# Folding the ALiBi slopes into the queries' sums of squares on VectorE, in a fused attention and mixture-of-experts kernel

**Trace summary.** The page is one execution under the profiler, slowest core; times in us unless marked ns, Lnnn a source line. Parts: engine busy times, 40 slices in busy tenths (PEclk is TensorE's granted clock), DMA queues, the critical chain, the costliest instruction groups (busy, mean ns, idle before and its releaser), DMA issues.

```text
span 520.1 us, 11688 instructions
## 1 busy us (share of the span) xinstructions
PE 427.0 (82%) x2793; PEld 307.0 (59%) x2793; DVE 381.3 (73%) x1401; ACT 358.6 (69%) x1091; POOL 325.0 (62%) x492
## 2 busy tenths in 40 slices
PE   0557243999998889988997997999899799889986
PEld 0555122677776657656665774766577566657663
DVE  3854613656562888798888988888788889889884
ACT  1334124566665969978896996798599788869864
POOL 2285778940001689588867968876795888678140
PEclk9855657899999989999999999899899999999999
DMA  7940111222221000001000000000100000010010
GB/s 218 349 146 32 45 40 57 61 73 78 81 67 42 1 1 23 2 11 32 1 0 25 16 0 20 20 0 0 30 10 0 20 20 0 0 35 5 2 42 11
DMA packets 28159, 21.04 MB, mean 40 GB/s; under 512 B 3512, under 2 KB 25312, under 8 KB 28000
## 3 DMA queue, kind: packets, MB, share of 16 engines
q1 hardware_dynamic: 25264, 16.46, 10.7%
q0 software_dynamic: 2048, 4.20, 2.7%
q10 hardware_dynamic: 816, 0.03, 0.1%
HBM read 12.41 MB, written 8.26 MB: 40 GB/s over the span
## 4 chain that ended last, share of the span: by engine, by line
PE 52%; DVE 15%; issue 11%; POOL 7%; ACT 7%; DMA 5%; SPq 1%; DVEq 1%; ACTq 0%; POOLq 0%
PE bank L1062 7%; PE bank L920 6%; POOL slot_x L404 6%; PE bank L1053 6%; PE bank L921 5%; PE bank L922 5%; PE bank L1043 5%; PE bank L1008 5%; DVE arena_b L875 4%; PE bank L1130 3%; PE bank L1076 3%; DMA arena_b<-slot_x 3%; ACT arena_b L646 3%; DVE arena_b L835 2%; DMA arena_b<-in_L_ffn_wu_dram 2%
## 5 line engine op out<-in xcount | busy, mean ns | idle before, releaser
L646 ACT ACTIVATE arena_b<-arena_b,nmx 128x130 f32<-128x130 f32 (+1 forms) x256 | 114.6, 455 | 23.9 <-DVE nmx L875 19.8
L875 DVE CUSTOM_DVE_ANT_0 arena_b<-bank,bias 128x130 f32<-128x130 f32 (+1 forms) x256 | 81.0, 354 | 26.9 <-ACT arena_b L646 12.6
L859 DVE TENSOR_SCALAR arena_b<-arena_b,rden 128x130 f32<-128x130 f32 (+1 forms) x256 | 93.7, 411 | 4.5
L417 POOL TENSOR_TENSOR rpow<-ssm,mhalf 128x8 f32<-128x8 f32 x32 | 52.7, 1648 | 40.7 <-DVE ssm L846 40.6
L1062 PE MATMUL bank<-arena_a 64*128 64x130 f32 (+1 forms) x512 | 60.2, 354 | 21.7 <-DVE nmx L875 20.9
L430 POOL TENSOR_TENSOR arena_b<-arena_b,rnorm 128x512 f32<-128x512 f32 x64 | 66.7, 1043 | 8.4 <-POOL rnorm L420 3.2
L1053 PE MATMUL bank<-ident,arena_b 128*128 128x128 f32 x384 | 67.4, 285 | 5.5 <-DVE arena_b L859 5.4
L584 ACT ACTIVATE arena_b<-bank 128x512 f32<-128x512 f32 x64 | 38.3, 599 | 32.2 <-PE bank L922 30.9
L1053 PEld LDWEIGHTS bank<-ident,arena_b 128*128 128x128 f32 x384 | 43.9, 141 | 25.0 <-DVE arena_b L859 12.6
L842 DVE TENSOR_REDUCE ssq<-arena_b 128x8 f32<-128x512 f32 x64 | 43.5, 680 | 17.2 <-ACT arena_b L584 17.0
L414 POOL TENSOR_TENSOR rnorm<-ssm,mhalf 128x8 f32<-128x8 f32 x32 | 52.7, 1648 | 2.3 <-DVE ssm L846 2.1
(11 more groups left out here) (202 smaller groups left out, 1034.5 us busy)
## 6 DMA issues: line engine op xcount, KB each, us to landing
slot_x<-probT SPq DMA_DIRECT2D x3, 832.0 KB, 9.8
arena_b<-slot_x SPq DMA_DIRECT2D x39, 64.0 KB, 1.9
slot_y<-arena_b SPq DMA_DIRECT2D x39, 64.0 KB, 1.5
arena_b<-in_L_ffn_wd_dram SPq DMA_DIRECT2D x1, 1024.0 KB, 9.9
arena_b<-in_L_attn_Wkv_dram SPq DMA_DIRECT2D x1, 1024.0 KB, 8.7
arena_b<-in_L_attn_x_dram SPq DMA_DIRECT2D x8, 128.0 KB, 2.1
out_dram<-arena_b SPq DMA_DIRECT2D x8, 128.0 KB, 1.8
arena_b<-in_L_attn_Wq_dram SPq DMA_DIRECT2D x1, 512.0 KB, 6.4
```

What stands on the lines that cost most here:

```text
L417: gp.tensor_tensor(rpow[:, j, :], ssm[:, j, :], mhalf[:, 0:HEADS // 2], ALU.pow).then_inc(g.pw, 1)
L646: sc.activation(prob[:, h % 4, c], sim[h % 2][:, c], ACT.Exp, scale=-1.0, bias=nmx[:, h % HEADS, t:t + 1], accum_out=den[:, h % HEADS, t:t ...
L859: ve.tensor_scalar(pr, pr, rden[:, h % HEADS, t:t + 1], None, ALU.mult).then_inc(g.pn, 1)
L875: ve.tensor_tensor_reduce(out=sim[h % 2][:, c], in0=bank[h % 2][:, c], in1=bias[:, c], scale=-SLOPES[h], scalar=3e38, op0=ALU.add, op1=ALU ...
```

**Old kernel.**

- time, median of 3: 521.77 us (521.53 to 573.03)
- profiled execution: time, span: 521.88 us, 520.1 us
- busy: PE, DVE, ACT, POOL: 82%, 73%, 69%, 62%
- power for queries, POOL L417, x32: 1.648 us each
- multiplication by 1/slope, POOL L420, x32: 0.210 us each
- power for keys, POOL L414, x32: 1.648 us each
- multiplication of the block, POOL L430, x64: 1.043 us each
- maximum, DVE L846, x64: 0.172 us median, 0.981 us longest
- normalisation of probabilities, DVE L859, x256: 0.348 us median, 1.186 us longest
- the chain that ended last: PE 52%, DVE 15%, issue 11%, POOL 7%

**Task.**

```python
q = (xn @ Wq)          # per head
q = _l2norm(q) * q_scale
k = _l2norm(k) * k_scale
sim = jnp.einsum('bhid,bhjd->bhij', q, k) * SCALE
irow = jnp.arange(j - n, j)
jcol = jnp.arange(j)
bias = -jnp.abs(jcol[None, :] - irow[:, None]).astype(sim.dtype)
slopes = jnp.asarray(_alibi_slopes(h))[:, None, None]   # 2 ** (-(h + 1) / 2)
sim = sim + slopes * bias
```

**Modification.** For queries the sum of squares is multiplied by slope squared in the same VectorE instruction that takes the maximum; GpSimd's power of that product is already 1/(slope * norm), so its multiplication, with the semaphore between the two, goes. Keys are unchanged.

```diff
--- before.py
+++ after.py
@@ -73,7 +73,7 @@
         slot = sb("slot", [P, NT, TOPK], I32)
         tile_expert = sb("tile_expert", [P, SLOT_TILES], I32)
         mhalf = sb("mhalf", [P, 64])
-        rslope = sb("rslope", [P, HEADS])
+        slope2 = sb("slope2", [P, HEADS])
         g_col, b_col = sb("g_col", [P, 1]), sb("b_col", [P, 1])
 
 
@@ -138,7 +138,7 @@
         den = sb("den", [P, HEADS, TB])
         rden = sb("rden", [P, HEADS, TB])
         ssq = [sb(f"ssq{i}", [P, HEADS // 2]) for i in range(2)]
-        ssm, rpow, rnorm = (sb(n, [P, 8, HEADS // 2]) for n in ("ssm", "rpow", "rnorm"))
+        ssm, rnorm = (sb(n, [P, 8, HEADS // 2]) for n in ("ssm", "rnorm"))
         xs_late = [sb(f"xs_late{i}", [P, SEQ], F32R) for i in range(2)]
         slot_now = sb("slot_now", [P, TB, TOPK], I32)
         w_now = sb("w_now", [P, TB, TOPK])
@@ -195,7 +195,7 @@
 
             "m_xps", "m_xhi", "m_xlo", "m_gups", "m_th", "m_ga", "m_h", "m_hps", "m_hT", "m_yps", "m_yev",
 
-            "xhi", "xlo", "late_hi", "late_lo", "ksq", "red", "ssm_ready", "pw", "r_ready", "kqn",
+            "xhi", "xlo", "late_hi", "late_lo", "ksq", "red", "ssm_ready", "r_ready", "kqn",
             "sh_th", "sh_a", "sh_h", "sh_hi", "sh_lo", "shd",
             "sps", "ttr", "exp", "rd", "pn", "ptps", "ptev_a", "ptev_d", "pvd", "oev", "oread",
             "pnc", "pn_hi", "pn_lo", "yev", "zc", "fin", "stored", "res_in", "gath", "passed", "now",
@@ -367,7 +367,7 @@
             gp.memset(one8[:], 1.0).then_inc(g.poolc, 1)
             gp.memset(nvT, 0.0).then_inc(g.poolc, 1)
             for h in range(HEADS):
-                gp.memset(rslope[:, h:h + 1], 1.0 / SLOPES[h]).then_inc(g.poolc, 1)
+                gp.memset(slope2[:, h:h + 1], 2.0 ** -(h + 1)).then_inc(g.poolc, 1)
             gp.iota(iota_e[:], [[1, E]], base=0, channel_multiplier=0, allow_small_or_imprecise_dtypes=True).then_inc(g.poolc, 1)
             gp.iota(iota_s[:], [[1, SLOT_TILES]], base=0, channel_multiplier=0, allow_small_or_imprecise_dtypes=True).then_inc(g.poolc, 1)
 
@@ -410,15 +410,7 @@
                     j = nth(c, w, t)
                     nb = b + 1
                     pool.wait_ge(g.ssm_ready, 8 * nb + j + 1)
-                    if w == 0:
-                        gp.tensor_tensor(rnorm[:, j, :], ssm[:, j, :], mhalf[:, 0:HEADS // 2],
-                                         ALU.pow).then_inc(g.r_ready, 1)
-                    else:
-                        gp.tensor_tensor(rpow[:, j, :], ssm[:, j, :], mhalf[:, 0:HEADS // 2],
-                                         ALU.pow).then_inc(g.pw, 1)
-                        pool.wait_ge(g.pw, 4 * nb + 2 * c + t + 1)
-                        gp.tensor_tensor(rnorm[:, j, :], rpow[:, j, :], rslope[:, c * 8:c * 8 + 8],
-                                         ALU.mult).then_inc(g.r_ready, 1)
+                    gp.tensor_tensor(rnorm[:, j, :], ssm[:, j, :], mhalf[:, 0:HEADS // 2], ALU.pow).then_inc(g.r_ready, 1)
 
             def scale_by_norm(b, job):
                 kind, c, w, t, i, n = job
@@ -843,7 +835,11 @@
                     dve.wait_ge(g.red, 8 * nb + j + 1)
                     if part != "ahead":
                         dve.wait_ge(g.r_ready, 8 * nb + j - 7)
-                    ve.tensor_scalar(ssm[:, j, :], ssq[j % 2][:], L2_EPS2, None, ALU.max).then_inc(g.ssm_ready, 1)
+                    if w == 0:
+                        ve.tensor_scalar(ssm[:, j, :], ssq[j % 2][:], L2_EPS2, None, ALU.max).then_inc(g.ssm_ready, 1)
+                    else:
+                        ve.scalar_tensor_tensor(out=ssm[:, j, :], in0=ssq[j % 2][:], scalar=L2_EPS2, in1=slope2[:, c * 8:c * 8 + 8],
+                                                op0=ALU.max, op1=ALU.mult).then_inc(g.ssm_ready, 1)
 
             def entry(part, b, steps=range(HEADS)):
                 whose = PARTS[part]
```

**Estimate beforehand.** The prediction took the attention loop's chain of waits over TensorE, ScalarE and VectorE as the bound. From 521.8 us it took 1.3 us (1.6 us gained over 8 passes, less 0.3 us added work): 520.5 us, range 518.3 to 522.8 us.

**Effect.** Run time went up by 0.54%.

| | before | after |
|---|---|---|
| median of 32 runs | 522.84 us (lowest 518.76) | 525.23 us (lowest 521.43) |
| ratio after to before | | 1.0054, 95% interval 1.0032 to 1.0076 |
| profiled execution: time, span | 521.88, 520.1 us | 527.5, 525.8 us |
| GpSimd busy | 325.0 us | 320.9 us |

The account below looks back on a forecast made before the run.

Parts of the forecast that it names:

- GpSimd off the path: Attention loop: GpSimd, busy three quarters of each pass, reaches the chain once per pass; its 10 us saving nearly all off path.
- The added operation on VectorE: Second operation on 8 columns in a 0.17 us VectorE instruction: 0 to 0.05 us each, at most 1.6 us in 32.
- The gain of the sum: Attention loop: VectorE goes about 0.2 us earlier per pass, 1.6 us over 8 passes, before 0.3 us for added work.
- The one hold that the chain showed: Probability normalisations at 314.50 us, 1.57 us beside GpSimd's large multiplication, usually 0.55 us; the multiplication comes about 0.2 us earlier.
- its way to a slower kernel: Multiplications 0.3 us earlier hold another chain VectorE instruction up to 0.4 us per pass: 3.2 us, 525 us; no separate chance.

**Why the prediction of a gain was wrong.**

The main cause: without its small multiplication, one of GpSimd's four query blocks per sequence starts its large multiplication (128x512, 1.04 us) about 0.3 us earlier, and now just as VectorE is to start the second of the two instructions that normalise a head's probabilities. That one, 128x258 elements, is then held until GpSimd is done: 1136 ns once and 1181 to 1187 ns six times, instead of 351 ns, on the chain of waits that ended last. With the small multiplication put back at this one block, into a tile nobody reads, the pair of normalisations took 0.55 us again instead of 1.39 us, and a pass of the loop over the sequences that holds one stretch of 3.4 us at half clock went from 46.33 to 45.74 us (45.69 us before the change). The kernel then took 522.6 us, 1.0027 of the time before (0.9995 to 1.0059). With it put back at the three other blocks instead, the hold stayed and the kernel took 526.2 us, 1.0097 (1.0059 to 1.0136).

- **The prediction had GpSimd off the path, reaching the chain once per pass.** As a description of before this stands. But a busy share says nothing of what an engine does to another while it runs: GpSimd's busy time fell by 4 us and the kernel got slower.
- **The added operation on VectorE was put at up to 0.05 us each.** It costs nothing: 168 ns against 172 ns, and with VectorE's part alone the kernel took 521.2 us, 0.9988 of the time before (0.9955 to 1.0021).
- **The gain of the sum was mis-sized.** The one hold that the chain showed, of GpSimd's next large multiplication over VectorE's next pair of normalisations, was to shorten by 0.2 us in each of 8 passes. The mechanism is there, but it gave 0.13 us (1166 ns became 1033 ns), and the place stands seven times in the kernel, so 0.9 us and not 1.6 us.
- **The step that failed: only the collision that the chain already showed was followed, and the other blocks were not.** The forecast did name, as its way to a slower kernel, an earlier start falling on another VectorE instruction, but it put the hold at up to 0.4 us and gave the sum to the gain; its range ended at 522.8 us, below that rival's 525 us. That the rival's 525 us lies near the measured 525.2 us is luck: it was 8 holds of 0.4 us, and the runs show seven that cost 0.65 us each, less a relief that the forecast did not name. The hold is not bounded by the shift but by GpSimd's instruction: VectorE's ended 0.15 us behind it. Before, it had been running for 0.3 us when GpSimd began, and ran its 351 ns through; moved by 0.3 us, both begin at once (359.71 and 359.72 us), and 0.84 us are lost at the instruction. Behind it the loss shrinks, with the 0.13 us taken off, to 0.64 us at the end of the pass. That the two starts lay 0.3 us apart, the size of the shift, could be read in the timeline of the kernel before.
- **A gain that was not forecast.** At full clock the other three blocks, starting earlier, hold VectorE's normalisations less: three pairs that took 1.34, 0.94 and 1.38 us before take 0.92, 0.55 and 1.18 us. With the colliding block put right, a pass takes 44.16 us against 44.44 us before, and the busy time of the normalisations in such a pass falls from 13.10 to 11.76 us. In passes with the half-clock stretch there is no such gain (45.74 against 45.69 us): the busy time there was already 10.75 to 11.09 us before.
- **The sum as it should have been.** Per pass + 0.65 us, less 0.28 us at full clock and less nothing otherwise, seven times: 2.6 to 4.6 us. Measured: 0.54% of 522.8 us = 2.8 us, with an interval of 1.7 to 4.0 us.

The Trainium skill (SBUF — State Buffer, "Who interferes with whom") says that a VectorE instruction in a two-port performance mode, which a `tensor_scalar` can enter, contends with GpSimd, and that whoever issues first gets the shared pair of ports for the whole instruction while the other blocks fully. The trace agrees at the new collision on the blocking: GpSimd began at 359.71 us, VectorE's second normalisation at 359.72 us, and it ended at 360.90 us, 0.15 us behind the end of GpSimd's at 360.75 us. Who issued first can't be told from starts that close: at the pair of normalisations that was held already before the change, VectorE's record starts first (405.86 against 405.90 us), and yet VectorE was held, 1.17 us. The same section says that a `tensor_reduce` does not contend on this chip; in the kernel before, the sum of squares that ran beside the multiplication at 402.86 us took its usual 0.68 us. That the ports are the means is the skill's statement; the runs show who holds whom, and for how long.

What stays open is TensorE's clock. A pass with a 3.4 us stretch at 1.2 GHz 4 to 6 us behind its start costs 1.25 us more (45.69 against 44.44 us), and one with a stretch twice as long 2.8 us (46.94 against 44.16 us, with the colliding block put right). Such stretches fall differently from one kernel's profiled execution to the next, and whether a changed pass length makes them more frequent can't be told from one execution of each. They are not the cause of the loss per pass: the five passes behind the first store of the kernel after and of the one with the colliding block put right have like stretches (two passes with 3.4 us, one with 6.8 us, two at or near full clock), and the sum is 229.77 against 226.74 us, 0.61 us a pass. What share of the whole-kernel difference they add or hide is not shown: the mean granted clock of the timed runs was 0.929 for the kernel after and 0.943 for the one before (in the runs beside the experiments), but 0.941 for the slowest, with the small multiplication put back at the three other blocks. It may be why the 0.28 us that a pass gains at full clock does not appear in the whole-kernel times (1.0027, 0.9995 to 1.0059).

**What to carry to other kernels.**

Before shortening an engine that is off the critical path, look in the timeline for what its long instructions will run beside once they start earlier, at every place in the loop and not only where the chain already shows a hold. The loss can be most of the length of the instruction that holds, however small the shift: here 0.3 us moved, 0.84 of 1.04 us lost. Compare passes of the loop with like stretches of granted clock, at like places of the pass, and not by their mean clock alone; it separates effects of 0.3 us that whole-kernel times of this spread can't.

**What the hardware showed beyond expectation.**

A multiply and a maximum in one two-input VectorE instruction on 128x8 cost the same as the maximum alone (168 and 172 ns). A 128x258 scaling on VectorE took 351 ns when it was under way as GpSimd's 1.04 us multiplication began, and 1186 ns when both started together. GpSimd's own multiplication kept its 1.04 us in both. Between the two lie holds in part: with the colliding block put right, a 128x130 scaling that started 0.21 us behind such a multiplication (295.45 against 295.24 us) took 0.92 us, usually 0.29 us, and ended 0.09 us behind it.
